# A mixture-of-experts layer stack: gather indices copied early, one gather waited for at a time, the second expert tile turned later

## The chip, the core and the metric

The kernel runs on one core of one Trainium2 chip. Its engines work side by side and meet only at semaphores: TensorE (PE; its weight loads are listed as PEld) multiplies and transposes, VectorE (DVE), ScalarE (ACT) and GpSimd (POOL) do element-wise work, SyncE (SP) issues transfers. DMAs are issued from the queues of SP, ACT and POOL. The metric is the time of one execution on the device in microseconds (us), lower is better.

## The reference

Two layers over 2048 tokens of width 1024. Only what matters here, in the reference's own terms (names shortened, layer 2 in words):

```python
# layer 1
q      = quantise(x, thresholds, deltas, zero_points)      # 8 buckets by magnitude
logits = q @ gate_w                                         # [2048, 8]
topv, topi = top_k(logits, 2)
w      = softmax(topv)
x1     = x + sum over the 2 chosen experts e of  w[e] * (q @ expert_w[e])     # expert_w: [8, 1024, 1024]
# layer 2: a dense product with adapters, then a clustered linear layer
y      = x1 @ w1.T + b1 + scale * (x1 @ A.T) @ B.T          # adapter chosen per batch row
dense  = y @ w2.T + b2
out    = x1 + where(token selected and row selected by the centroids' softmax, dense, 0)
```

All of it is float32.

## The kernel before, in words

Each core engine has its program written out by hand, in one function per engine; semaphores are waited for by hand too. The order is thus what the code says.

**Up to about 360 us** the input is quantised, the products of the second layer's weights are formed, and the logits are computed. Then VectorE sorts the 4096 (token, expert) pairs by expert into tiles of 128 rows (`toku`: which token stands in which row; `slotu`: where each token's two results will stand; `used`: the number of tiles). With this input there are 36 tiles: experts 0, 1 and 2 have one tile each, expert 3 has four, expert 4 one, expert 5 sixteen, expert 6 eleven, expert 7 one. Tiles 0, 1, 2 thus need three different weights in a row, and tile 3 a fourth.

**Expert stage, about 385 to 817 us.** For tile s:
- POOL gathers its 128 rows from `q_dram` into `tin` (`gather`, L515 to L523).
- TensorE transposes them in 8 steps into the PSUM tile `pst` (`turn_rows`, L1263 to L1267, semaphore `t_T`).
- The transposed tile is split in a high and a low part. For tiles 0 and 1, ScalarE writes the high part (`take_first`, L692, `t_hi`) and VectorE the low part straight out of `pst` (`lower_first`, L982 to L985, `t_lo`). From tile 2 on, ScalarE copies `pst` twice and POOL does the subtraction (`rest`, L529 to L533).
- TensorE multiplies: 8 chunks k of the contraction, 6 matmuls each, 48 in all (`multiply`, L1271 to L1294). Two chunks are a quarter; a quarter waits for its chunks of the expert's weights (`exp_lo`, L1287).
- `multiply(s)` also transposes the next tile s + 1. It does so before its own 48 matmuls, behind a wait for `t_lo` of its own tile (L1273 to L1277), which tells that `pst` has been read.
- ScalarE writes the result to `yout` and stores it to `y_dram` (`give`, L702 to L708).

**Expert weights.** There are two slots, one for even and one for odd experts. An expert has 8 chunks; of each the high part is written by a cast and the low part by a subtraction (`lower`, L978 to L980). Experts 0 and 1 lie in `raw0` and `raw1` when the stage begins; ScalarE makes their casts, VectorE their subtractions, in the order of L987 to L995: eight chunks of expert 0, `lower_first(0)`, two chunks of expert 1, `lower_first(1)`, six chunks of expert 1. From expert 2 on VectorE does both (`expert`, L997 to L1006, cast at L1004) from `stage`, a ring of four chunks that SP fills (`fetch`).

**Between the layers, about 817 to 844 us.** The merged weights of layer 2 come in from `m_dram` (L428) and are split by ScalarE (L772) and VectorE (`merged`, L1012 to L1016, L1018 and L1105). When the last result is stored, POOL gathers each token's two expert results from `y_dram`, `gring` (semaphore `ga_in`) and `tin` (`gb_in`), first for token tiles 0 and 1 (L564 to L569), then in a loop. A gather copies its column of indices to `idx` (L518), waits for that copy, and issues the indirect DMA (L521). VectorE adds them with their weights to x in two instructions (`total`, L1028 to L1038), TensorE transposes the sum (`turn_x1`, L1304) and starts layer 2.

**Layer 2, about 844 to 1079 us**, runs over eight pairs of token tiles (`pair`, L1333).

Of the kernel before, what the change touches and what calls it, by code (L numbers as in the profile page):

```python
# [61 lines left out]
CP = KC // PARTS  # L62
# [27 lines left out]
def build(nc, x, thresholds, deltas, zero_points, adapter, gate_w, expert_w, w1, b1, lora_a, lora_b,  # L90
# [5 lines left out]
    y_dram = scratch("y_dram", [MT * P, H], F32)  # L96
# [3 lines left out]
    with ExitStack() as ctx:  # L100
# [55 lines left out]
        idx = sb("idx", [P, 2, 2], U32)  # L156
        slotu = sb("slotu", [P, 2, NT], U32)
# [88 lines left out]
        idx_ready = sem("idx_ready")  # L246
# [6 lines left out]
        pick_seen = sem("pick_seen")  # L253
# [19 lines left out]
        gb_in = [sem(f"gb_in{i}") for i in range(2)]  # L273
# [46 lines left out]
        def if_rows(engine, count, s, sure):  # L320

            return nullcontext() if sure else engine.If(count > s)
# [144 lines left out]
        def _(pool):  # L467
# [47 lines left out]
            def gather(source, table, column, n, to, b, landed):  # L515

                copies[0] = copies[0] + 1
                nc.gpsimd.tensor_copy(idx[:, n, b:b + 1], table[:, column]).then_inc(idx_ready, 1)  # L518
                pool.wait_ge(idx_ready, copies[1] + copies[0])
                pool.sem_inc(idx_seen, 1)  # L520
                nc.gpsimd.indirect_dma_start(  # L521
                    out=to[:, b, :], out_offset=None, in_=source,
                    in_offset=bass.IndirectOffsetOnAxis(ap=idx[:, n, b:b + 1], axis=0)).then_inc(landed[b], 16)  # L523
# [37 lines left out]
            pool.wait_ge(ends_known, 1)  # L561
            all_of = [pool.value_load(stored[0:1, b:b + 1], min_val=8 * FULL, max_val=8 * MT + 8) for b in range(2)]
            for b in range(2):
                pool.wait_ge(y_store[b], all_of[b])  # L564
            pool.sem_inc(idx_seen, 1)
            copies[:] = [0, count]
            for b in range(2):
                for n, (to, landed) in enumerate(((gring, ga_in), (tin, gb_in))):
                    gather(y_dram, slotu[:, n, :], slice(b, b + 1), n, to, b, landed)  # L569
            with pool.Fori(1, NT // 2) as i:  # L570
                copies[:] = [4 * i, count]
                for b in range(2):
# [212 lines left out]
        def _(dve):  # L785
# [242 lines left out]
            def total(i, b, t):  # L1028

                dve.wait_ge(xc_in[b], 16 * i + 16)  # L1030
                dve.wait_ge(ga_in[b], 16 * i + 16)
                dve.wait_ge(gb_in[b], 16 * i + 16)
                at = (lambda n: wts[:, n, t:t + 1]) if isinstance(t, int) else (
                    lambda n: wts[:, n, bass.ds(t, 1)])
                chain(V.scalar_tensor_tensor(gring[:, b, :], gring[:, b, :], at(0), stage[:, b, :],
                                             ALU.mult, ALU.add))
                V.scalar_tensor_tensor(gring[:, b, :], tin[:, b, :], at(1), gring[:, b, :],
                                       ALU.mult, ALU.add).then_inc(x1_ready, 1)  # L1038

# [105 lines left out]
        def _(pe):  # L1145
# [117 lines left out]
            def turn_rows(nth, s, b):  # L1263
                pe.wait_ge(tin_in[b], 16 * nth)
                for k in range(KC):
                    last = nc.tensor.transpose(pst[:, k, :], tin[:, b, k * P:(k + 1) * P], ident[:, :])  # L1266
                last.then_inc(t_T, 1)  # L1267
# [2 lines left out]

            def multiply(s, b, nth, sure, ahead=True):  # L1271

                with if_rows(pe, count, s, sure):  # L1273
                    pe.wait_ge(t_lo, s + 1)
                if ahead:
                    with if_rows(pe, count, s + 1, sure):
                        turn_rows(nth, s + 1, 1 - b)  # L1277
                at = (lambda tab: tab[0:1, s:s + 1]) if isinstance(s, int) else (
                    lambda tab: tab[0:1, bass.ds(s, 1)])
                need = pe.value_load(at(mt_need), min_val=CP, max_val=E * KC)  # L1280
                base = pe.value_load(at(mt_par), min_val=0, max_val=SLOT1)
                with if_rows(pe, count, s, sure):
                    pe.wait_ge(y_out, s + 1)
                    pe.sem_inc(turn_seen, 1)
                    for k in range(KC):
                        if k % CP == 0:
                            pe.wait_ge(exp_lo, need + k)  # L1287
                        for sp_, mp in ((0, 0), (0, 1), (1, 0)):
                            for h in range(2):
                                last = mm(main[:, b, h * NB:(h + 1) * NB], split[:, b, sp_, k, :],  # L1290
                                          wslots[:, bass.ds(base + mp * WE + k * H + h * NB, NB)],
                                          k == 0 and (sp_, mp) == (0, 0), k == KC - 1 and (sp_, mp) == (1, 0))
                        if k % CP == CP - 1:
                            last.then_inc(tile_done, 1)  # L1294

            turn_rows(1, 0, 0)
            for first, end, sure in PAIRS:
                with pe.Fori(first, end) as i:
                    multiply(2 * i, 0, i + 1, sure)
                    multiply(2 * i + 1, 1, i + 2, sure)  # L1300
            multiply(MT - 1, 0, 0, False, ahead=False)
# [99 lines left out]
```

## Time and profile before

| | |
|---|---|
| median of 3 runs | 1081.73 us (1081.0 to 1081.83) |
| the profiled execution's own time | 1080.53 us |
| its span, first to last instruction | 1078.7 us |
| busy share PE, DVE, ACT, POOL | 84%, 54%, 44%, 19% |
| chain that ended last, by engine | PE 62%, DVE 26%, issue 5%, ACT 4%, DMA 2% |
| mean granted clock of TensorE | 0.908 of full speed |

The profile is one execution. Its page groups instructions by source line; the trace behind it gives single instructions in order of time ("timeline"), the chain of work that ended last, waits, and busy time in chosen stretches with TensorE's granted clock, which is 1.00 at 2.4 GHz and 0.50 at 1.2 GHz. What lies off the chain costs nothing until it comes onto it.

### The profile page before, as it was taken

Reading aid. Unit: us, or ns where it says so; the run is one execution under the profiler, and the core shown is the slowest. Engines: PE = TensorE matmul, PEld = TensorE weight load, DVE = VectorE, ACT = ScalarE, POOL = GpSimd, SP = SyncE. Lnnn points to the kernel's source line nnn. Section 1 sums busy time; section 2 is a strip of 40 time slices with the busy share of each in tenths; the row PEclk is TensorE's granted clock in tenths of the full one; section 3 lists DMA queues with packets and bytes.
Section 4 is the critical chain, followed back from the end, with each engine's and each line's share of the span. In section 5 each row is a group of like instructions: output and inputs, shape, how many; then the busy total and the mean of one; then the engine's idle time right before and its main releaser. Section 6 shows DMA issues by size and latency. Waiting matters only on the chain.

```text
span 1078.7 us, 13170 instructions
## 1 busy us (share of the span) xinstructions
PE 900.7 (84%) x4141; PEld 698.5 (65%) x4142; DVE 587.7 (54%) x572; ACT 471.8 (44%) x427; POOL 202.1 (19%) x200
## 2 busy tenths in 40 slices
PE   1298949949823269999999999999993899999997
PEld 1255525525523258788888888888882788778885
DVE  2779899999998799867000001500003455555553
ACT  6768899999994503222322222222223311222220
POOL 0000001010000023443232233323212212222200
PEclk9788969969955569999999999999997899999999
DMA  5443262222152528858222222622218344444420
GB/s 185 118 125 104 80 233 100 80 99 98 60 197 68 224 79 303 316 201 308 97 78 97 84 91 79 220 97 78 93 57 259 128 163 163 163 163 153 134 86 40
DMA packets 50487, 148.42 MB, mean 138 GB/s; under 512 B 15584, under 2 KB 15584, under 8 KB 50272
## 3 DMA queue, kind: packets, MB, share of 16 engines
q1 hardware_dynamic: 32320, 83.25, 22.8%
q0 software_dynamic: 12384, 45.98, 12.5%
q10 hardware_dynamic: 5760, 18.89, 4.4%
q8 instruction: 13, 0.21, 0.1%
q14 instruction: 10, 0.08, 0.0%
HBM read 106.32 MB, written 45.45 MB: 141 GB/s over the span
## 4 chain that ended last, share of the span: by engine, by line
PE 62%; DVE 26%; issue 5%; ACT 4%; DMA 2%; DVEq 1%; POOL 0%; ACTq 0%; POOLq 0%
PE main L1147 53%; DVE qrow L866 10%; DVE buckets L852 4%; PE psg L1147 3%; PE pst L1266 3%; DVE mask L847 2%; DVE wslots L979 2%; DVE wslots L1004 1%; PE pst L1307 1%; DVE qrow L862 1%; PE psl L1147 1%; ACT buckets L662 1%; DMA par<-n_L_cond_scaling_factors 1%; DVE gring L852 1%; DVE yout L852 1%
## 5 line engine op out<-in xcount | busy, mean ns | idle before, releaser
L1147 PE MATMUL main<-wslots,split 128*128 (+1 forms) x2496 | 587.0, 393 | 0.9 <-DVE wslots L979 0.9
L1147 PEld LDWEIGHTS main<-wslots,split 128*128 128x128 f32 x2496 | 464.9, 188 | 99.6 <-issue 4.6
L706 ACT COPY yout<-main 128x1024 f32<-128x1024 f32 x36 | 36.5, 1014 | 295.5 <-PE main L1147 295.5
L1004 DVE CAST wslots<-stage 128x1024 fp32r<-128x1024 f32 x48 | 46.1, 960 | 177.3 <-PE main L1147 174.9
L1147 PE MATMUL main<-raw,stage 128*128 128x512 f32 x288 | 132.0, 615 | 1.1 <-ACT raw L594 1.1
L532 POOL TENSOR_TENSOR split<-gring,split 128x1024 fp32r<-128x1024 f32 x34 | 83.2, 2448 | 251.3 <-ACT gring L700 251.3
L1147 PEld LDWEIGHTS main<-raw,stage 128*128 128x128 f32 x288 | 56.1, 199 | 67.2 <-issue 65.7
L866 DVE COPY_PREDICATED qrow<-mask,buckets 128x2048 f32<-128x2048 uint8 x40 | 99.0, 2474 | 0.7
L1015 DVE TENSOR_TENSOR wslots<-wslots 128x1088 fp32r<-128x1088 f32 x8 | 9.8, 1285 | 133.6 <-ACT wslots L772 133.6
L662 ACT ACTIVATE buckets<-xa,par 128x2048 int32<-128x2048 f32 x40 | 80.5, 2013 | 0.0
L666 ACT ACTIVATE buckets<-buckets,par 128x2048 f32<-128x2048 int32 x40 | 79.8, 2005 | 0.0
L1219 PE MATMUL pst<-ident,qrow 128*128 128x128 f32 x120 | 20.4, 326 | 63.9 <-DVE qrow L866 63.9
L979 DVE TENSOR_TENSOR wslots<-stage,wslots 128x1024 fp32r<-128x1024 f32 x48 | 65.1, 1355 | 1.7
L1219 PEld LDWEIGHTS pst<-ident,qrow 128*128 128x128 f32 x120 | 17.3, 176 | 64.3 <-DVE qrow L866 64.3
L852 DVE TENSOR_SCALAR buckets<-buckets,par 128x2048 f32<-128x2048 f32 x40 | 54.3, 1356 | 5.8 <-ACT buckets L666 5.8
L749 ACT CAST lowr<-stage 48x256 fp32r<-48x256 f32 x8 | 3.2, 402 | 107.2 <-DVE stage L1048 107.2
L1147 PEld LDWEIGHTS psl<-gw,qT 128*128 128x128 f32 x256 | 39.1, 238 | 13.1 <-ACT qT L611 9.9
L1266 PE MATMUL pst<-ident,tin 128*128 128x128 f32 x288 | 39.2, 281 | 9.9 <-DMA tin<-q_dram,idx 6.9
L1147 PE MATMUL psl<-gw,qT 128*128 128x8 f32 x256 | 38.9, 288 | 9.4 <-ACT qT L611 9.1
L699 ACT CAST split<-pst 128x1024 fp32r<-128x1024 f32 x34 | 34.5, 1016 | 27.7 <-ACT yout L706 23.9
L521 POOL DMA_INDIRECT tin<-q_dram,idx x36 | 40.9, 1137 | 29.9 <-POOL idx L518 28.3
L1266 PEld LDWEIGHTS pst<-ident,tin 128*128 128x128 f32 x288 | 34.9, 145 | 14.9 <-DMA tin<-q_dram,idx 7.1
(193 smaller groups left out, 893.5 us busy)
## 6 DMA issues: line engine op xcount, KB each, us to landing
stage<-in_L_ffn_expert_w SPq DMA_DIRECT2D x48, 512.0 KB, 5.2
y_dram<-yout ACTq DMA_DIRECT2D x36, 512.0 KB, 2.6
xa<-in_x SPq DMA_DIRECT2D x8, 1024.0 KB, 6.3
q_dram<-qrow SPq DMA_DIRECT2D x8, 1024.0 KB, 4.1
raw<-in_L_ffn_expert_w SPq DMA_DIRECT2D x16, 512.0 KB, 6.4
stage<-in_x SPq DMA_DIRECT2D x16, 512.0 KB, 5.2
out<-yout SPq DMA_DIRECT2D x16, 512.0 KB, 2.7
m_dram<-mev POOLq DMA_DIRECT2D x8, 544.0 KB, 3.0
```

The costliest lines, as they stand in the source:

```text
L521: nc.gpsimd.indirect_dma_start(out=to[:, b, :], out_offset=None, in_=source, in_offset=bass.IndirectOffsetOnAxis(ap=idx[:, n, b:b + 1], ax ...
L532: nc.gpsimd.tensor_tensor(split[:, b, 1, :, :], gring[:, b, :].rearrange("p (k i) -> p k i", k=KC), splitf[:, b, 0, :, :], ALU.subtract).t ...
L662: nc.scalar.activation(wide(bucket[g]).bitcast(I32), wide(xa[:, p % 2, :, :]), ACT.Copy, scale=by(par2[:, 1, :], g)).then_inc(steps_ready, 1)
L666: nc.scalar.activation(wide(bucket[g - 1]), wide(bucket[g - 1]).bitcast(I32), ACT.Copy, scale=by(par[:, 1, :], g - 1)).then_inc(scaled, 1)
L706: nc.scalar.copy(yout[:, b, :], main[:, b, :]).then_inc(y_out, 1)
L852: V.tensor_scalar(wide(bucket[g]), wide(bucket[g]), by(par2[:, 2, :], g), by(par2[:, 3, :], g), ALU.max, ALU.min).then_inc(clipped, 1)
L866: last = V.copy_predicated(row, wide(mask[:, g % 4, :, :]), wide(bucket[g]))
L979: V.tensor_tensor(expart(wslots, odd, 1)[:, c, :], whole, expart(wf, odd, 0)[:, c, :], ALU.subtract).then_inc(exp_lo, 1)
L1004: V.tensor_copy(expart(wslots, odd, 0)[:, c, :], stage[:, c % RING, :]).then_inc(exp_hi, 1)
L1147: return nc.tensor.matmul(o, l, r, start=start, stop=stop)
L1219: last = nc.tensor.transpose(main[:, 0, k * P:(k + 1) * P] if t == NT - 1 else pst[:, k, :], qrow[:, t // 2 % 2, t % 2, k * P:(k + 1) * P] ...
L1266: last = nc.tensor.transpose(pst[:, k, :], tin[:, b, k * P:(k + 1) * P], ident[:, :])
```

## The change

Three places are edited.

1. POOL copies the index columns of the first four gathers from `y_dram` ahead of the wait for the stores, waits for the four copies once, then waits for the stores and issues the four indirect DMAs in a row, with no copy between them.
2. In `total`, VectorE waits for the second gather (`gb_in`) behind the first of its two instructions instead of ahead of it; a semaphore increment stands between that wait and the second instruction.
3. In `multiply(0)` on TensorE, the transposition of tile 1 stands behind the first quarter (12 matmuls) of tile 0, no longer ahead of its matmuls. To do this the first two tiles are written out ahead of the loop.

```diff
@@ gpsimd
+            for b in range(2):
+                for n in range(2):
+                    nc.gpsimd.tensor_copy(idx[:, n, b:b + 1], slotu[:, n, b:b + 1]).then_inc(idx_ready, 1)
+            pool.wait_ge(idx_ready, count + 4)
             for b in range(2):
                 pool.wait_ge(y_store[b], all_of[b])
             pool.sem_inc(idx_seen, 1)
-            copies[:] = [0, count]
             for b in range(2):
                 for n, (to, landed) in enumerate(((gring, ga_in), (tin, gb_in))):
-                    gather(y_dram, slotu[:, n, :], slice(b, b + 1), n, to, b, landed)
+                    nc.gpsimd.indirect_dma_start(
+                        out=to[:, b, :], out_offset=None, in_=y_dram,
+                        in_offset=bass.IndirectOffsetOnAxis(ap=idx[:, n, b:b + 1], axis=0)).then_inc(landed[b], 16)
@@ vector, total
                 dve.wait_ge(ga_in[b], 16 * i + 16)
-                dve.wait_ge(gb_in[b], 16 * i + 16)
...
                 chain(V.scalar_tensor_tensor(gring[:, b, :], gring[:, b, :], at(0), stage[:, b, :],
                                              ALU.mult, ALU.add))
+                dve.wait_ge(gb_in[b], 16 * i + 16)
+                dve.sem_inc(pick_seen, 1)
@@ tensor, multiply
+                late = isinstance(s, int) and s == 0
                 with if_rows(pe, count, s, sure):
                     pe.wait_ge(t_lo, s + 1)
-                if ahead:
+                if ahead and not late:
                     with if_rows(pe, count, s + 1, sure):
                         turn_rows(nth, s + 1, 1 - b)
...
                         if k % CP == CP - 1:
                             last.then_inc(tile_done, 1)
+                        if late and k == CP - 1:
+                            turn_rows(nth, s + 1, 1 - b)
 
             turn_rows(1, 0, 0)
+            for b in range(2):
+                multiply(b, b, b + 1, True)
             for first, end, sure in PAIRS:
-                with pe.Fori(first, end) as i:
+                with pe.Fori(max(first, 1), end) as i:
```

TensorE's program at the start of the expert stage, before. The rows named `tin` are transpositions, those named `main` matmuls of tile 0; the loads read two table values for tile 0:

```order
L1266 MATMUL pst<-ident,tin 128x128 x7
L1298 UNCONDITIONAL_BRANCH
L1298 ISA
L1264 ISA [waits t_lo]
L1266 MATMUL pst<-ident,tin 128x128 [waits tin_in1]
L1266 MATMUL pst<-ident,tin 128x128 x7
L1280 ISA
L1280 TENSOR_LOAD mt_need
L1280 ISA x2
L1281 REGISTER_ALU
L1281 TENSOR_LOAD mt_par
L1281 ISA x2
```

And now, the same place up to the end of the first quarter of tile 0 (its matmuls cut to the first and the last rows; line numbers are those of the changed kernel):

```order
L1272 MATMUL pst<-ident,tin 128x128 x7
L1287 TENSOR_LOAD mt_need [waits t_lo]
L1287 ISA x2
L1288 TENSOR_LOAD mt_par
L1288 ISA x2
L1153 ISA [waits y_out,exp_lo]
L1153 MATMUL main<-wslots,split 128x512
...
L1153 MATMUL main<-wslots,split 128x512 x3
L1272 MATMUL pst<-ident,tin 128x128 [waits tin_in1]
L1272 MATMUL pst<-ident,tin 128x128 x7
L1294 REGISTER_ALU
```

Tile 1's transposition has moved behind the two loads and behind twelve matmuls.

POOL's program at the first gathers of expert results, before:

```order
L518 COPY idx<-slotu 128x1 [waits y_store0,y_store1]
L519 REGISTER_ALU
L521 DMA gring<-y_dram,idx 128x1024 [waits idx_ready]
L518 COPY idx<-slotu 128x1
L519 REGISTER_ALU
L521 DMA tin<-y_dram,idx 128x1024 [waits idx_ready]
```

These six rows stand twice there. Now:

```order
L565 COPY idx<-slotu 128x1 x4
L566 REGISTER_ALU
L572 DMA gring<-y_dram,idx 128x1024 [waits y_store1,idx_ready,y_store0]
L572 DMA tin<-y_dram,idx 128x1024
L572 DMA gring<-y_dram,idx 128x1024
L572 DMA tin<-y_dram,idx 128x1024
```

The copies stand ahead of the wait for the stores, and the four DMAs are one behind the other.

## Rows read from the trace of the kernel before

**Rows 1.** Timeline, start of the expert stage: start, us, engine, line, what, [idle before <-releaser]

```profile
388.74 1.22 DVE L984 TENSOR_TENSOR split<-pst,split 128x1024 fp32r<-128x1024 f32 x1
390.10 1.97 PE L1266 MATMUL pst<-ident,tin 128*128 128x128 f32 x8 [3.01 <-DVE split L984]
391.99 12.34 PE L1147 MATMUL main<-wslots,split 128*128 x48
393.14 1.23 DVE L984 TENSOR_TENSOR split<-pst,split 128x1024 fp32r<-128x1024 f32 x1 [0.92 <-ACT split L694]
394.29 6.89 DVE L979 TENSOR_TENSOR wslots<-raw,wslots 128x1024 fp32r<-128x1024 f32 x6
404.17 1.04 PE L1266 MATMUL pst<-ident,tin 128*128 128x128 f32 x8
404.96 11.17 PE L1147 MATMUL main<-wslots,split 128*128 x48
```

**Rows 2.** Lines 1280 and 1284 on TensorE's sequencer, 389.5 to 392 us: durations in ns, starts

```profile
L1280 PEldq TENSOR_LOAD <-mt_need x1: 321/321/321, 390.2 to 390.2; - x1
L1284 PEldq EVENT_SEMAPHORE  x1: 51/51/51, 391.7 to 391.7; - x1
```

**Rows 3.** Line 1004 on VectorE, 394.2 to 437.9 us: ns min/median/max

```profile
L1004 DVE CAST wslots<-stage x16: 685/688/2885, 401.1 to 435.8; 128x1024 fp32r<-128x1024 f32 x16
```

**Rows 4.** Timeline, weights and matmuls of tile 3

```profile
419.87 2.54 POOL L532 TENSOR_TENSOR split<-gring,split 128x1024 fp32r<-128x1024 f32 x1 [6.33 <-ACT gring L700]
420.07 2.88 DVE L1004 CAST wslots<-stage 128x1024 fp32r<-128x1024 f32 x1
428.54 8.45 PE L1147 MATMUL main<-wslots,split 128*128 x36
430.45 1.23 DVE L979 TENSOR_TENSOR wslots<-stage,wslots 128x1024 fp32r<-128x1024 f32 x1
436.56 1.22 DVE L979 TENSOR_TENSOR wslots<-stage,wslots 128x1024 fp32r<-128x1024 f32 x1
437.92 2.99 PE L1147 MATMUL main<-wslots,split 128*128 x12 [0.93 <-DVE wslots L979]
```

**Rows 5.** The page's costliest group: busy, mean ns | idle before, what ended it

```profile
L1147 PE MATMUL main<-wslots,split 128*128 (+1 forms) x2496 | 587.0, 393 | 0.9 <-DVE wslots L979 0.9
```

**Rows 6.** Stretches, TensorE: us, PE busy (instructions), granted clock, DMA share, GB/s

```profile
394.00:395.00 1.00, 1.00 (x5) 0.76 0.51 66
436.00:438.00 2.00, 1.07 (x6) 1.00 0.54 162
845.00:846.00 1.00, 1.00 (x6) 0.98 0.93 365
1074.00:1075.00 1.00, 0.00 (x0) 0.50 0.00 0
```

**Rows 7.** TensorE's waits from 843 us to the end: us, times, longest

```profile
PE main L1147 <- DVE stage L1123: 3.0, 1, 3.0
```

**Rows 8.** Timeline, between the layers

```profile
821.62 7.30 DVE L1015 TENSOR_TENSOR wslots<-wslots 128x1088 fp32r<-128x1088 f32 x6 [133.62 <-ACT wslots L772]
824.29 1.07 POOL L518 COPY idx<-slotu 128x1 uint32<-128x1 uint32 x1 [22.89 <-DMA y_dram<-yout]
826.18 1.18 POOL L521 DMA_INDIRECT gring<-y_dram,idx  x1 [0.82 <-POOL idx L518]
828.57 1.20 POOL L521 DMA_INDIRECT tin<-y_dram,idx  x1 [0.81 <-POOL idx L518]
832.74 0.96 POOL L521 DMA_INDIRECT tin<-y_dram,idx  x1 [0.81 <-POOL idx L518]
833.08 1.28 DVE L1035 SCALAR_TENSOR_TENSOR gring<-gring,wts,stage 128x1024 f32<-128x1024 f32 x1 [4.08 <-DMA tin<-y_dram,idx]
835.74 1.97 PE L1307 MATMUL pst<-ident,gring 128*128 128x128 f32 x8 [18.49 <-DVE gring L1037]
841.97 1.97 PE L1307 MATMUL pst<-ident,gring 128*128 128x128 f32 x8 [4.26 <-DVE split L1042]
```

**Rows 9.** Line 521, 815 to 850 us, eight gathers

```profile
DMA to landing us min/median/max: 4.2/4.6/5.3
```

## The prediction, made before the changed kernel was run

> **What bounds the kernel now.** I read the page's groups first, then the waits of TensorE, then the timeline at the two places that the diff touches. From the start of the expert stage TensorE is the bound nearly everywhere: the 2496 matmuls of that stage waited for 0.9 us in all, and it was one wait, for VectorE's weights [rows 5], in front of the last quarter of tile 3 at 437.92 [rows 4]. From 843 us on TensorE waited once, for 3.0 us in the tail [rows 7]. Two stretches are not TensorE's: the head of the expert stage, where VectorE prepares weights chunk by chunk, and 817 to 844 us, where the chain goes through store, gathers and VectorE. All three edits lie in these two stretches. What the reader is to see in the first is that the chain does not turn to TensorE when its matmuls start at 391.99; it stays with VectorE until 437.92, because tiles 0 to 3 use up four experts' weights faster than VectorE makes them.
>
> **The first expert tile (edit 3).** The edit takes a transposition of 1.97 us [rows 1] from in front of tile 0. Two things become late.
>
> First, TensorE gains little. The table loads ran beside that transposition, from 390.2 to 391.7 [rows 2], and the first matmul came at 391.99. They now stand alone behind the same wait for `t_lo`, so the first matmul comes at about 391.6, 0.4 earlier and not 1.97.
>
> Second, tile 1's transposition is what VectorE's queue waits for. VectorE already sat idle 0.92 us in front of its split of tile 1 at 393.14 [rows 1]; behind it in the queue stand six chunks of expert 1, all of expert 2 and all of expert 3. Now twelve matmuls go first. At full clock one takes 11.17 / 48 = 0.233 us [rows 1], at half 0.465. The clock rose at about 394.4 (0.76 is the mean of that microsecond [rows 6]), 4.3 us after the transposition at 390.10; at the other cold start it rose at 845.0, 3.0 us after 841.97 [rows 6, 8]. If it rises 4.3 us after 391.6, nine of the twelve are slow: 4.2 + 0.7 = 4.9 us, and tile 1 is transposed at 396.5. A rise after 3.0 us gives 395.9, no rise in time 391.6 + 5.6 = 397.2. The transposition takes 1.04 at full clock and 1.97 at half [rows 1]. From its start to VectorE's split were 393.14 - 390.10 = 3.04 us with a slow one, so 2.1 with a fast one. VectorE starts the split at 396.5 + 2.1 = 398.6, **5.5 us later** than before. The ends are 395.9 + 2.1 = 398.0 (4.9 later) and 397.2 + 3.0 = 400.2 (7.1 later). I take 5.5, since the rise 4.3 us after the start is the row of this very place.
>
> Does this delay reach tile 3? VectorE has no wait left to hide it in: after 394.29 its sixteen casts run at a median of 0.688 us one behind the other [rows 1, 3], and the only long ones are three collisions with POOL's subtraction, such as 2.88 us from 420.07 beside POOL's from 419.87 [rows 4]. Tiles 2, 3 and 4 cause these three, before as now, so they cost the same. The Trainium skill, page "SBUF — State Buffer", section "SBUF: two separate sides", has VectorE and GpSimd share a port pair as an exclusive lock in which the loser fully blocks; the cast of 2.88 us against 0.688 agrees. So the last chunk of expert 3 is ready at 437.79 + 5.5 = 443.3, and TensorE starts the last quarter of tile 3 there instead of at 437.92. TensorE itself is only some 1.5 us later by then (0.4 earlier, nine slow matmuls where there were five, one transposition inside), so this is a wait: **+5.5 us on the path**, between 4.9 and 7.1. Tiles 0 to 2 don't feel it: expert 1's last chunk comes at 401.2 + 5.5 = 406.7, before tile 1's last quarter.
>
> **The clock in that wait.** The third quarter of tile 3 needs the chunk that ended at 430.45 + 1.23 = 431.7, now 437.2; its 12 matmuls take 2.8 us, to 440.0. The last quarter comes at 443.3, so TensorE is idle 3.3 us in one piece, where it was idle 0.93. After 0.93 the clock stood at 1.00 [rows 6]; after most of the 3.0 us wait of the tail it was at 0.50 [rows 6, 7]. I expect it to fall. A fall costs half of the slow time that follows, 3.0 to 4.3 us by the two cold starts, so 1.5 to 2.15, say **+1.8 us**.
>
> **The gathers (edits 1 and 2).** The last store is seen at 824.29. Then came the copy (1.07), a wait (0.82), the first gather at 826.18, again copy and wait, and the second at 828.57 [rows 8]. The copies now lie behind the last work of POOL in the expert stage, where POOL waited 22.89 us; they cost nothing there. The first gather starts at about 824.4, the second one issue time (1.18) later at 825.6, the third at 826.8, the fourth at 828.0. VectorE began its first addition at 833.08, 4.5 us after the second gather's start [rows 8]; landing takes 4.2 to 5.3 us [rows 9]. The first gather lands at 828.9, the second at 830.1. VectorE is busy with the merged weights until 828.9 [rows 8]. With edit 2 it adds the first at 829.05 and the second from 830.35 to 831.65, where it now ends at 835.7. Edit 1 alone would give 830.15 and 832.8. Landings of 5.3 us would give 832.2, and the least possible is VectorE's own end, 828.9 + 2.6 = 831.5. The gain is **3.9 us**, between 3.3 and 4.1, of which edit 2 has about 1. From there to the second transposition at 841.97 everything was VectorE and TensorE work in a row, and the third and fourth gathers land by 833.3, ahead of the second pair of additions (834.3), so the gain goes on to layer 2, where TensorE waits for nothing. The increments added in the loop are 0.05 us on VectorE, which is not the bound there.
>
> **Sum.** 5.5 + 1.8 - 3.9 = **+3.4 us**. Against the profiled execution: 1080.53 + 3.4 = 1083.9. The median of the runs is 1081.73, 1.2 higher, so I forecast 1085.1. A difference under about 0.2% (2.2 us) can't be told from none.
>
> **The rivals.**
> - *The clock holds in the wait of tile 3.* For it: the 0.93 us wait left it at 1.00, and matmuls stand close by on both sides. Against it: the tail. Then +5.5 - 3.9 = +1.6 (0.8 to 3.2), 1083.3.
> - *VectorE makes up the delay, and the kernel gets faster.* If it was paced between 394 and 437 by something other than its own work, chiefly SP's fills of the ring, a later start would be caught up. Against it: casts and subtractions follow each other without a wait. With all of it caught up, -0.4 - 3.9 = -4.3: 1077.4. It decides the sign once less than 3.9 us of the delay reaches 437.8 with no fall of the clock, and makes a measurable gain below 1.7.
> - *The gathers don't come earlier as fully as they are issued.* Beside VectorE's subtractions a gather's issue took 1.18 to 1.20 instead of 0.96 [rows 8], and four in a row have never been seen in this trace. If each of the first two waited for one VectorE instruction (7.30 / 6 = 1.2 us), the second would start at 828.1 and land at 832.5 to 833.4: a gain of 1.0 to 1.9, say 1.5, so +5.8: 1087.5. The same page's box on a GpSimd-issued DMA (descriptors can't be written while VectorE holds the shared pair) is the rule that speaks for this; the 1.18 against 0.96 shows only a fifth of a microsecond of it.
>
> **How the numbers follow.** Forecast 0.60, clock holds 0.22, delay made up 0.08, gathers slow 0.10. Above +2.2 us lie the forecast, the slow gathers and a quarter of the clock's case: slower 0.75. The rest of that case is within 0.2%: 0.17. Faster 0.08. The range goes from the low part of the clock's case (+0.5, 1082.2) to the long delay with the dearer fall and the small gain (7.1 + 2.15 - 3.3 = +6.0) or slow gathers, 1087.8.
>
> **What would show it.** In the profile after: first matmul of tile 0 near 391.6 and twelve of them ahead of tile 1's transposition; VectorE idle in front of its second split 6.4 us instead of 0.92; a wait of TensorE for VectorE's weights of about 3.3 us in front of the last quarter of tile 3, which ends 5.5 us later than 437.92; clock 0.50 behind it for some 3 to 4 us. Relative to the last store, the first gather at once, the others 1.2 us apart, and TensorE's first transposition of layer 2 7.5 us behind the store instead of 11.5. I am wrong if VectorE's delay shrinks on its way to tile 3, if the clock stays up, or if the landings stretch.

## The result and the profile after

The changed kernel takes 1087.01 us in the median (16 runs, 1082.99 to 1089.28) against 1081.15 of the kernel before (16 runs, 1077.48 to 1082.63): 1.0048 times as long, 95% interval 1.0036 to 1.0059, so **slower by about 5.2 us** (3.9 to 6.4). The forecast was +3.4 us and 1085.1. The profiled execution has a span of 1085.4 us against 1078.7.

The start of the expert stage after the change, timeline as in [rows 1] (TensorE's line 1266 is now 1272, line 1147 is 1153; VectorE's line 984 is now 989, line 979 is 984, line 1004 is 1009):

```profile
386.25 1.97 PE L1272 MATMUL pst<-ident,tin 128*128 128x128 f32 x8 [6.95 <-DMA tin<-q_dram,idx]
...
389.80 1.22 DVE L989 TENSOR_TENSOR split<-pst,split 128x1024 fp32r<-128x1024 f32 x1
...
392.72 5.48 PE L1153 MATMUL main<-wslots,split 128*128 x12 [4.51 <-DVE wslots L984]
398.00 1.44 PE L1272 MATMUL pst<-ident,tin 128*128 128x128 f32 x8
399.20 8.46 PE L1153 MATMUL main<-wslots,split 128*128 x36
...
400.52 1.23 DVE L989 TENSOR_TENSOR split<-pst,split 128x1024 fp32r<-128x1024 f32 x1 [7.23 <-ACT split L699]
...
401.67 6.89 DVE L984 TENSOR_TENSOR wslots<-raw,wslots 128x1024 fp32r<-128x1024 f32 x6
```

VectorE is idle 7.23 us ahead of its second split, where it was idle 0.92. Its first split began 1.06 us later in this execution (389.80 against 388.74), so twelve matmuls and a transposition now cost VectorE 400.52 - 393.14 - 1.06 = 6.3 us. The first matmul gained 0.3 (392.72 - 391.99 - 1.06 = -0.33).

Tile 3, the rows that answer to [rows 4]: its second and its third quarter now wait (0.71 and 2.90 us), where only the fourth did.

```profile
432.23 3.03 PE L1153 MATMUL main<-wslots,split 128*128 x12
...
435.97 3.01 PE L1153 MATMUL main<-wslots,split 128*128 x12 [0.71 <-DVE wslots L984]
436.44 2.17 DVE L1009 CAST wslots<-stage 128x1024 fp32r<-128x1024 f32 x1 [0.62 <-DMA stage<-in_L_ffn_expert_w]
...
441.88 7.38 PE L1153 MATMUL main<-wslots,split 128*128 x24 [2.90 <-DVE wslots L984]
...
444.24 1.23 DVE L984 TENSOR_TENSOR wslots<-stage,wslots 128x1024 fp32r<-128x1024 f32 x1
...
449.10 1.04 PE L1272 MATMUL pst<-ident,tin 128*128 128x128 f32 x8
```

The row of 444.24 is the last chunk of expert 3 (445.47), that of 449.10 the transposition of tile 4. Between the two lie 3.63 us; before, it was 440.75 - 437.78 = 2.97.

The group of the page that answers to [rows 5]; 8.1 us of waiting instead of 0.9, 4.5 of it the first matmul of the stage, which was preceded by the transposition before:

```profile
L1153 PE MATMUL main<-wslots,split 128*128 (+1 forms) x2496 | 591.7, 395 | 8.1 <-DVE wslots L984 8.1
```

Stretches of TensorE around that wait (columns as in [rows 6]):

```profile
440.00:442.00 2.00, 0.12 (x1) 1.00 0.50 182
442.00:444.00 2.00, 2.00 (x8) 0.80 0.99 389
444.00:446.00 2.00, 2.00 (x6) 0.50 0.84 303
446.00:448.00 2.00, 2.00 (x9) 0.85 0.95 350
```

The granted clock fell to 0.50 behind the 2.90 us wait, at about 443.2, and was back at 1.00 before 448.

Between the layers, the rows that answer to [rows 8]; line 572 issues the gathers:

```profile
830.00 7.30 DVE L1020 TENSOR_TENSOR wslots<-wslots 128x1088 fp32r<-128x1088 f32 x6 [133.62 <-ACT wslots L777]
...
832.56 1.99 POOL L572 DMA_INDIRECT gring<-y_dram,idx  x1 [22.33 <-DMA y_dram<-yout]
834.85 2.08 POOL L572 DMA_INDIRECT tin<-y_dram,idx  x1 [0.30 <-issue]
...
837.23 0.94 POOL L572 DMA_INDIRECT gring<-y_dram,idx  x1 [0.30 <-issue]
...
837.84 1.28 DVE L1039 SCALAR_TENSOR_TENSOR gring<-gring,wts,stage 128x1024 f32<-128x1024 f32 x1 [0.46 <-DMA gring<-y_dram,idx]
838.47 1.47 POOL L572 DMA_INDIRECT tin<-y_dram,idx  x1 [0.31 <-issue]
840.34 1.28 DVE L1043 SCALAR_TENSOR_TENSOR gring<-tin,wts,gring 128x1024 f32<-128x1024 f32 x1 [1.22 <-DMA tin<-y_dram,idx]
...
841.68 1.97 PE L1318 MATMUL pst<-ident,gring 128*128 128x128 f32 x8 [16.05 <-DVE gring L1043]
```

The landing times of the four gathers in that stretch, which answer to [rows 9] (median 4.6 before):

```profile
DMA to landing us min/median/max: 5.2/5.3/5.8
```

The chain of work through the last store tells when it landed, which the timeline doesn't. Before:

```profile
818.64 5.49 DMA y_dram<-yout
...
824.31 1.06 POOL idx L518
```

And after:

```profile
827.02 4.62 DMA y_dram<-yout
...
831.78 0.78 issue
832.56 1.23 POOL gring L572
```

The store landed at 824.13 before and at 831.64 after. Before, POOL's copy started 0.2 us behind that. Now the first gather starts 0.92 us behind it: 0.78 us of "issue" stand in front of the gather though no copy does. Then the first gather is issued for 1.99 us and the second for 2.08, while VectorE works on the merged weights (to 837.3), and VectorE can add the second one 5.49 us after its issue began, where that took 4.51 before (833.08 - 828.57). From the store's landing to layer 2's first transposition are 10.04 us instead of 11.61, so **1.6 us are gained, where 3.9 were forecast**.

**Where the time went, by stage.** Five moments cut each profiled execution in stages: the start of tile 0's transposition, the start of tile 4's, the issue of the last store to `y_dram`, its landing, and the start of layer 2's first transposition. This table, worked out from the timelines and chains of all profiled executions, is what the experiments below are read by.

```
kernel               tile 0 to 4   tile 0 to store   store to landed   landed to layer 2
before                   55.63          433.52              5.49             11.61
after                    62.85          440.77              4.62             10.04
turn_only                62.90          440.79              4.57             11.49
turn_first_chunk         60.51          438.40              5.62             11.53
turn_filled              61.39          439.32              5.61             11.59
unroll_only              55.88          433.80              3.96             11.77
gathers_only             55.31          433.20              5.29             10.23
copies_only              55.82          433.74              6.20             11.00
second_wait_only         55.74          433.63              4.53             10.07
gathers_quiet            55.91          433.83              5.54              9.16
after_split_last         55.33          433.22              5.11              9.56
gathers_split_last       55.82          433.75              4.75              9.76
four_loads               54.35          432.27              4.12              9.35
loads_only               55.70          433.63              4.15             11.83
```

The recorded expectations below count from POOL's first instruction behind the store ("seen"). That is 0.2 us behind the landing without edit 1 and 0.9 us behind it with edit 1, so a comparison from there gives edit 1 some 0.8 us too much.

The change costs 62.85 - 55.63 = 7.2 us in the first four tiles, and all of it stays to the last store (440.77 - 433.52 = 7.25). It gains 1.6 between the store's landing and layer 2. Three things vary outside the change: the store took 3.96 to 6.20 us to land, in no order that follows the edits (4.62 in the changed kernel, 0.9 less than before); the head of the program, which no kernel here changes, ended at 385.1 to 386.8 in these executions; and the first matmuls of layer 2 differ by a microsecond with the moment at which the clock rises.

### The profile page after: what moved, and what is told of

The parts are those of the page before. It is cut to its first block, busy times and chain, and to the rows that moved or that the text cites. A ratio compares the mean times of both kernels' runs of the same rounds, so it can differ in the third digit from the quotient of the medians.

```text
span 1085.4 us, 13171 instructions
## 1 busy us (share of the span) xinstructions
PE 905.3 (83%) x4141; PEld 701.0 (65%) x4142; DVE 588.0 (54%) x572; ACT 471.7 (43%) x427; POOL 205.2 (19%) x200
## 4 chain that ended last, share of the span: by engine, by line
PE 63%; DVE 26%; issue 4%; ACT 4%; DMA 2%; DVEq 0%; ACTq 0%; POOL 0%; POOLq 0%; SPq 0%
PE main L1153 54%; DVE qrow L871 10%; DVE buckets L857 4%; PE psg L1153 3%; PE pst L1272 3%; DVE mask L852 2%; DVE wslots L984 2%; PE pst L1318 1%; DVE qrow L867 1%; DVE wslots L1009 1%; PE psl L1153 1%; DMA par<-n_L_cond_scaling_factors 1%; ACT buckets L667 1%; DVE gring L857 1%; DVE yout L857 1%
## 5 line engine op out<-in xcount | busy, mean ns | idle before, releaser
L532 POOL TENSOR_TENSOR split<-gring,split 128x1024 fp32r<-128x1024 f32 x34 | 84.9, 2496 | 249.5 <-ACT gring L705 249.5
L521 POOL DMA_INDIRECT tin<-q_dram,idx x36 | 41.5, 1153 | 29.9 <-POOL idx L518 28.3
```

The source lines that it names most:

```text
L521: nc.gpsimd.indirect_dma_start(out=to[:, b, :], out_offset=None, in_=source, in_offset=bass.IndirectOffsetOnAxis(ap=idx[:, n, b:b + 1], ax ...
L532: nc.gpsimd.tensor_tensor(split[:, b, 1, :, :], gring[:, b, :].rearrange("p (k i) -> p k i", k=KC), splitf[:, b, 0, :, :], ALU.subtract).t ...
```

## The experiments

Each time is against the kernel before on the same chip; a difference of 0.1% is 1.1 us. Single executions of one kernel spread over 2.5 to 8 us, so a ratio near one says little, and the stage table is read beside it. The table has one execution of each kernel: in those that leave tile 1's transposition where it was, the first stage went from 54.35 to 55.91 us.

**gathers_only**: edits 1 and 2 without edit 3, that is, the change with this put back:

```diff
-                if ahead and not late:
+                if ahead:
...
-                        if late and k == CP - 1:
-                            turn_rows(nth, s + 1, 1 - b)
```

> Edits 1 and 2 alone, the transposition of tile 1 where it was. From the change's trace: the stretch from the last store's issue to TensorE's first transposition of layer 2 shrank from 835.74 - 818.64 = 17.1 us to 841.68 - 827.02 = 14.7 us, so 2.4 us faster than before. By the prediction's own sum it would be 3.9 us faster. If the two edits cost something elsewhere, less than 2.

Measured: 0.9989 (0.9978 to 1.0), 1.2 us faster, at most 2.4. In its trace 10.23 us lie between the store's landing and layer 2 against 11.61, a gain of 1.4. So the two edits gain, but a third of what the prediction's sum had.

**turn_only**: edit 3 without edits 1 and 2.

```diff
-                if ahead:
+                late = isinstance(s, int) and s == 0
+                if ahead and not late:
...
+                        if late and k == CP - 1:
+                            turn_rows(nth, s + 1, 1 - b)
...
+            for b in range(2):
+                multiply(b, b, b + 1, True)
             for first, end, sure in PAIRS:
-                with pe.Fori(first, end) as i:
+                with pe.Fori(max(first, 1), end) as i:
```

> Edit 3 alone. Theory 1 (VectorE's split of tile 1 is held up, and all its weight work behind it): about 7 us slower than before, with VectorE idle about 7 us ahead of its second split and TensorE waiting about 3.6 us in tile 3, the granted clock at 0.50 behind it. Theory 2 (the first two tiles written out ahead of the loop are what costs): also slower, but without these waits. By the prediction's sum 5.5 + 1.8 = 7.3 slower.

Measured: 1.0059 (1.0043 to 1.0074), 6.4 us slower. Tile 0 to tile 4 takes 62.90 us, as in the changed kernel to 0.05. Timeline of the stage's start and of tile 3:

```profile
392.60 4.67 PE L1147 MATMUL main<-wslots,split 128*128 x12 [4.42 <-DVE wslots L979]
397.10 1.04 PE L1266 MATMUL pst<-ident,tin 128*128 128x128 f32 x8
...
399.22 1.23 DVE L984 TENSOR_TENSOR split<-pst,split 128x1024 fp32r<-128x1024 f32 x1 [5.97 <-ACT split L694]
...
431.08 3.03 PE L1147 MATMUL main<-wslots,split 128*128 x12
...
438.08 11.19 PE L1147 MATMUL main<-wslots,split 128*128 x36 [3.97 <-DVE wslots L979]
...
444.17 1.22 DVE L979 TENSOR_TENSOR wslots<-stage,wslots 128x1024 fp32r<-128x1024 f32 x1
```

The wait of tile 3 stands at another quarter here, ahead of the second, and is one of 3.97 us; 36 matmuls behind it took 11.19 us, where 48 take 11.17 at full clock. The loss is edit 3's alone.

**unroll_only**: the first two tiles written out ahead of the loop as in edit 3, tile 1's transposition left where it was.

```diff
             turn_rows(1, 0, 0)
+            for b in range(2):
+                multiply(b, b, b + 1, True)
             for first, end, sure in PAIRS:
-                with pe.Fori(first, end) as i:
+                with pe.Fori(max(first, 1), end) as i:
```

> The first two tiles written out ahead of TensorE's loop, as in edit 3, but with tile 1's transposition where it was before. If VectorE's held-up queue is the whole cost of edit 3: no difference from before, 55.3 to 55.9 us from the first tile's transposition to the fifth's, as in all runs without edit 3. If the written-out code costs something by itself: a part of the 7.3 us shows.

Measured: 1.0003 (0.9991 to 1.0015), 55.88 us from tile 0 to tile 4. The written-out code costs nothing that shows.

**turn_first_chunk**: edit 3, with the transposition behind 6 matmuls instead of 12. Against turn_only:

```diff
-                        if late and k == CP - 1:
+                        if late and k == 0:
```

> Edit 3 alone, but with tile 1's transposition behind the first chunk (6 matmuls) of tile 0 instead of behind two chunks (12). If VectorE's delay is what goes onto the path: six slow matmuls less, 2.3 to 2.8 us less delay of VectorE's second split, so about 3.5 to 4 slower than before instead of 6.4. If the cost is in the written-out tiles: as edit 3 alone.

Measured: 1.0048 (1.003 to 1.0066); in the stage 60.51 us, 2.4 less than edit 3 alone and 4.9 more than before. VectorE's second split:

```profile
392.19 2.92 PE L1147 MATMUL main<-wslots,split 128*128 x6 [4.41 <-DVE wslots L979]
...
397.13 1.23 DVE L984 TENSOR_TENSOR split<-pst,split 128x1024 fp32r<-128x1024 f32 x1 [4.27 <-ACT split L694]
```

VectorE waits 4.27 us instead of 5.97, that is 1.7 less, the last chunk of expert 3 is ready 2.2 us sooner (56.93 us behind tile 0's transposition against 59.18), and the stage shortens by 2.4. The cost follows the number of matmuls put in front. The delay is not passed on unchanged: in turn_only it was 5.0 us at VectorE's split and 6.5 at the last chunk, here 3.3 and 4.3. Between the two lie VectorE's collisions with POOL and its waits for the ring, which differ from trace to trace.

**after_split_last**: the changed kernel with one line more. This takes away what makes VectorE wait, its order, not the work:

```diff
-                if c == 1:
+                if c == KC - 1:
                     lower_first(1)
```

> The changed kernel with one more edit: VectorE splits tile 1 behind all eight chunks of expert 1 instead of behind the second, so that its queue has 7 us of work before it needs tile 1's transposition. Theory 1: the delay of edit 3 is gone, VectorE is idle under 1 us ahead of the split, no long wait in tile 3; what stays is TensorE's own lateness of 0.5 to 1.5 us and the gathers' gain of 2.4: 1 to 2.5 us faster than before. Theory 2 (written-out tiles): still 4 to 6 us slower than before.

Measured: 0.9991 (0.9977 to 1.0005), no difference from the kernel before that is clear of noise, and 55.33 us from tile 0 to tile 4. Tile 1 is transposed as late as in the changed kernel, and VectorE no longer cares:

```profile
391.23 9.15 DVE L984 TENSOR_TENSOR wslots<-raw,wslots 128x1024 fp32r<-128x1024 f32 x8
393.00 4.54 PE L1153 MATMUL main<-wslots,split 128*128 x12 [4.54 <-DVE wslots L984]
397.38 1.03 PE L1272 MATMUL pst<-ident,tin 128*128 128x128 f32 x8
...
400.31 1.21 DVE L989 TENSOR_TENSOR split<-pst,split 128x1024 fp32r<-128x1024 f32 x1
```

Eight chunks run in one piece from 391.23 and the split follows at once. The whole 7.2 us are gone with one line of order on VectorE. This settles the cause of the loss.

**turn_filled**: edit 3 alone, with tiles 0 to 3 written out and twelve matmuls of no use in tile 3. Beside edit 3 (not shown here) and the longer written-out part:

```diff
+                        if isinstance(s, int) and s == 3 and k == 2:
+                            for f in range(12):
+                                mm(psl[:, :], split[:, b, 0, 0, :], ath[:, 0, 0:4, :], True, True)
```

> Edit 3 alone, with tiles 0 to 3 written out and twelve matmuls of no use (into a PSUM tile that nothing reads then, 2.8 us at full clock) ahead of the second quarter of tile 3, where TensorE otherwise waits 3.6 to 4.1 us in all. The output is the same. If the fall of the granted clock is a cost of its own: the clock stays at 1.00 through tile 3 and the kernel is 1.5 to 2.0 us faster than edit 3 alone, about 5 slower than before. If the fall costs nothing on top of the wait: as edit 3 alone, about 6.4 us slower than before, or a little more.

Measured: 1.0062 (1.0041 to 1.0083), so by the ratio no gain over edit 3 alone; the intervals are 3.4 and 4.5 us wide and can't tell 1.5. In the stage 61.39 us against 62.90, 1.5 less. The clock stood at 1.00 all through tile 3, though there was more work in it (TensorE's stretches, and the last chunk of expert 3):

```profile
434.00:436.00 2.00, 2.00 (x11) 1.00 0.96 369
438.00:440.00 2.00, 1.77 (x8) 1.00 0.63 258
440.00:442.00 2.00, 0.81 (x4) 1.00 0.80 272
```

```profile
443.55 1.22 DVE L979 TENSOR_TENSOR wslots<-stage,wslots 128x1024 fp32r<-128x1024 f32 x1
```

Only half of the 1.5 us is the clock's. The last chunk was ready 58.41 us behind tile 0's transposition (444.77 - 386.36) and in turn_only 59.18 (445.39 - 386.21), so 0.8 us came from VectorE, for which the added matmuls give no reason. From the last chunk to tile 4's transposition were 2.98 us here, 2.97 in the kernel before, 3.72 in turn_only and 3.63 in the changed kernel. By these distances the fall of the clock cost 0.7 us: the other slow matmuls ran while TensorE would have waited for the last chunk anyway.

**copies_only**: edit 1 alone.

```diff
+                for n in range(2):
+                    nc.gpsimd.tensor_copy(idx[:, n, b:b + 1], slotu[:, n, b:b + 1]).then_inc(idx_ready, 1)
+            pool.wait_ge(idx_ready, count + 4)
+            for b in range(2):
                 pool.wait_ge(y_store[b], all_of[b])
...
-                    gather(y_dram, slotu[:, n, :], slice(b, b + 1), n, to, b, landed)
+                    nc.gpsimd.indirect_dma_start(
```

> Edit 1 alone. By the prediction's sum 3 us faster than before. By what the changed kernel's trace shows (second gather issued for 2.08 us instead of 1.2, landing only 1.2 us behind the first addition's end), the second gather lands about 0.5 to 1.5 us earlier than before, so 0.5 to 1.5 faster.

Measured: 1.0005 (0.9992 to 1.0018), nothing that shows. From the store's landing to layer 2 it took 11.00 us, 0.6 less than before, and the store landed 6.20 us after its issue, the latest of all. A gain of 0.6 us can't be told from none by these runs. Both additions started only when the second gather was there:

```profile
829.14 2.08 POOL L572 DMA_INDIRECT tin<-y_dram,idx  x1 [0.31 <-issue]
...
834.65 1.28 DVE L1040 SCALAR_TENSOR_TENSOR gring<-gring,wts,stage 128x1024 f32<-128x1024 f32 x1 [4.18 <-DMA tin<-y_dram,idx]
```

**second_wait_only**: edit 2 alone.

```diff
-                dve.wait_ge(gb_in[b], 16 * i + 16)
...
+                dve.wait_ge(gb_in[b], 16 * i + 16)
+                dve.sem_inc(pick_seen, 1)
                 V.scalar_tensor_tensor(gring[:, b, :], tin[:, b, :], at(1), gring[:, b, :],
```

> Edit 2 alone. By the prediction the first sum's second half can start as soon as the second gather lands, so the first half of 1.28 us is hidden: 1 to 1.3 us less from the last store being seen to TensorE's first transposition of layer 2 (11.4 us in the runs without edits 1 and 2), and about 1 us faster. If the first gather lands too late to leave room for it: nothing.

Measured: 1.0007 (0.9997 to 1.0017), no gain. From the store's landing to layer 2 it took 10.07 us, 1.5 less, a little more than expected, and it was given back one step later. VectorE's next pair of additions:

```profile
837.33 1.28 DVE L1034 SCALAR_TENSOR_TENSOR gring<-gring,wts,stage 128x1024 f32<-128x1024 f32 x1
...
840.70 1.28 DVE L1038 SCALAR_TENSOR_TENSOR gring<-tin,wts,gring 128x1024 f32<-128x1024 f32 x1 [2.09 <-DMA tin<-y_dram,idx]
```

The first addition, now earlier, ran while POOL was issuing the third gather (issued for 1.73 us instead of 0.96, at 831.59), the fourth started at 834.33, 6.37 us before VectorE could add it, and the second token tile waited 2.09 us for it. From layer 2's first transposition to its second are 8.1 us here and 6.2 in the kernel before. With edit 1 as well, which brings the fourth gather forward, the second distance is 6.2 again (gathers_only) and edit 2 keeps its gain. To layer 2's second transposition gathers_only took 1.4 us less than before, edit 1 alone 0.8 less, and edit 2 alone 0.3 more.

**gathers_quiet**: edits 1 and 2, with four of VectorE's merged chunks ahead of the first sum and four behind it, where six and two were:

```diff
-            for k in range(KC // 2 + 2):
+            for k in range(KC // 2):
                 merged(k)
...
-            for k in range(KC // 2 + 2, KC):
+            for k in range(KC // 2, KC):
                 merged(k)
```

> Edits 1 and 2, with four merged chunks on VectorE ahead of the first sum and four behind it (six and two before), so that VectorE is done while the second gather is issued. If VectorE's work is what stretches the issue of a gather from 0.94 to 2.08 us: the part of the second gather's issue that lies behind VectorE's last chunk runs at the short time, it takes 1.0 to 1.5 us and lands about 1 us earlier. If four gathers in a row are what stretches it: 2.08 us again. The time of the whole gets worse either way, since two chunks of 1.22 us then stand in front of the second sum: 0.5 to 2 us slower than edits 1 and 2.

Measured: 1.0009 (0.9994 to 1.0023), by the two ratios 2 us slower than edits 1 and 2, as the two displaced chunks would have it. The first gather still started beside VectorE's last chunk, the other three behind it:

```profile
823.30 4.90 DVE L1020 TENSOR_TENSOR wslots<-wslots 128x1088 fp32r<-128x1088 f32 x4 [133.62 <-ACT wslots L777]
826.78 1.06 POOL L572 DMA_INDIRECT gring<-y_dram,idx  x1 [23.26 <-DMA y_dram<-yout]
828.15 0.94 POOL L572 DMA_INDIRECT tin<-y_dram,idx  x1 [0.30 <-issue]
...
832.21 1.28 DVE L1039 SCALAR_TENSOR_TENSOR gring<-gring,wts,stage 128x1024 f32<-128x1024 f32 x1 [3.93 <-DMA gring<-y_dram,idx]
```

The second gather is issued in 0.94 us and not in 2.08: it is VectorE's work that stretches it, not the four in a row. But the first took 1.06 us beside the same work, where it took 1.29 to 1.99 in the other versions, so not every issue is stretched alike. The landing did not get better (5.2 to 6.0 us in this trace), so it isn't the long issue that makes the landing long.

**gathers_split_last**: edits 1 and 2, tile 1's transposition where it was, and `lower_first(1)` behind all of expert 1's chunks. Against gathers_only:

```diff
-                if c == 1:
+                if c == KC - 1:
                     lower_first(1)
```

> Edits 1 and 2, the transposition of tile 1 where it was, and VectorE's split of tile 1 behind all eight chunks of expert 1. Theory 1: VectorE's 0.92 us of waiting ahead of that split is filled with its own work, and the 0.93 us wait of TensorE in tile 3 goes with it, so about 0.9 us faster than edits 1 and 2 alone, some 3.3 us faster than before. Theory 2: the same as edits 1 and 2 alone.

Measured: 0.9972 (0.9957 to 0.9987), 3.0 us faster than before. By the stage table this can't be put down to the split: tile 0 to 4 took 55.82 us, and TensorE still waited 1.0 us for weights in tile 3. VectorE's 0.92 us of waiting did go, but TensorE gained nothing by it. The intervals of this ratio and of gathers_only's (0.9989, 0.9978 to 1.0) overlap.

**four_loads**: the same with four loads of the merged weights in flight instead of two. Against gathers_split_last:

```diff
-        m_in = [sem(f"m_in{i}") for i in range(2)]
+        m_in = [sem(f"m_in{i}") for i in range(4)]
...
-                if k >= 2:
-                    sp.wait_ge(m_in[k % 2], 16 * (k // 2))
+                if k >= 4:
+                    sp.wait_ge(m_in[k % 4], 16 * (k // 4))
...
-                act.wait_ge(m_in[k % 2], 16 * (k // 2 + 1))
+                act.wait_ge(m_in[k % 4], 16 * (k // 4 + 1))
```

> The fastest version so far (edits 1 and 2, tile 1's split behind all of expert 1) with four instead of two loads of the merged weights in flight, so that they are through before the gathers start. If it is these loads beside them that stretch a gather's landing from 4.4 to 5.3 us: landings of 4.3 to 4.6, 0.8 us less from store seen to layer 2, and the store itself seen earlier; 1 to 2 us faster than that version. If not: as that version, 0.28% faster than before.

Measured: 0.9954 (0.9936 to 0.9972), 5.0 us faster than before, the fastest version. The last load is now issued at 815.1 us, 2.5 us ahead of the last store, where it came at 822.9 before, 4.3 us behind it, and the first addition starts the moment VectorE is free. The first four gathers landed in 4.3 to 5.5 us, median 5.3:

```profile
822.56 1.29 POOL L572 DMA_INDIRECT gring<-y_dram,idx  x1 [21.82 <-DMA y_dram<-yout]
824.16 2.07 POOL L572 DMA_INDIRECT tin<-y_dram,idx  x1 [0.30 <-issue]
...
827.86 1.21 DVE L1039 SCALAR_TENSOR_TENSOR gring<-gring,wts,stage 128x1024 f32<-128x1024 f32 x1
829.66 1.28 DVE L1043 SCALAR_TENSOR_TENSOR gring<-tin,wts,gring 128x1024 f32<-128x1024 f32 x1 [0.60 <-DMA tin<-y_dram,idx]
```

The second gather is waited for 0.60 us instead of 1.2 to 1.5. That the loads stretched the landings is not shown; the median is that of the changed kernel. Of this trace's time 1.3 us less than before lie in the first stage (54.35 us), which has nothing to do with loads that come 400 us later, 1.4 less in the store's landing, and 2.3 less between landing and layer 2, so a part of the 5.0 us may be luck of these runs.

**loads_only**: the kernel before with the diff of four_loads and nothing else.

> The kernel before with four instead of two loads of the merged weights in flight, nothing else. The fastest version had 0.46% less than before with this, 0.28% without it. If the extra loads in flight help by themselves: 1 to 2.5 us faster than before, most of it in the store being seen earlier and the gathers landing earlier. If they help only where the gathers are issued early: no difference.

Measured: 1.0003 (0.9988 to 1.0018). The store landed after 4.15 us, but from there to layer 2 it took 11.83, and the whole gained nothing. By itself the edit is worth nothing; what it adds beside the others is open.

## Why the prediction was right, and where it was wrong

The sign, the place and the mechanism of the loss were right: 1087.01 us lies in the range, and the kernel is slower because VectorE waits for tile 1. Of the sizes, two were off and cancelled, and the gathers' gain was more than twice too large.

- *TensorE gains 0.4 us, not 1.97, at its first matmul.* It gained 0.33.
- *VectorE's second split comes 5.5 us later (4.9 to 7.1).* It came 6.3 later. The clock rose at about 398.8 (it is 0.59 in the mean from 398 to 399), 6.1 us after the first matmul, not 4.3; twelve matmuls then took 5.3 us. In the trace of edit 3 alone they took 4.5, VectorE waited 5.97 instead of 7.23, and its split came 5.0 later.
- *VectorE has no wait in which to hide the delay.* Right in its effect: last chunk of expert 3 at 445.5, against 437.8 before, later by 6.6 when the 1.1 us of the later start are taken off. The reading was not exact: before, VectorE stood idle 0.63 and 0.90 us ahead of two of the sixteen casts, and after 0.41 and 0.62, so the idle time changed little and hid nothing. The order experiment confirms the queue as the cause.
- *The last quarter of tile 3 waits 3.3 us, and the clock falls.* It waited 2.90 us, but at the third quarter, since the collision with POOL's subtraction fell on another chunk. The clock fell. The two terms together were 5.5 + 1.8 = 7.3 us and the stage lost 7.2, but that they agree is luck: the last chunk came 6.6 us later, and the fall cost 0.7, since the distance from the last chunk to tile 4's transposition grew from 2.97 to 3.63. The forecast put the slow matmuls behind the wait for the last chunk, where all of their slowness counts; they came ahead of it, where TensorE had to wait for that chunk in any case.
- *The gathers gain 3.9 us (3.3 to 4.1).* **This is the term that was mis-sized.** The change's trace gained 1.6 us from the store's landing to layer 2, the two edits alone 1.4 in their trace and 1.2 in the ratio (0 to 2.4). The lower bound of 3.3 was too high. Three steps of the sum were too short. It let the first gather start 0.3 us behind the landing, taking the 0.82 us in front of a gather [rows 8] for the wait for the copy; with the copy gone the gather still started 0.92 behind the landing. It let the second gather start 1.2 us behind the first; it was 2.3, an issue of 1.99 us and 0.30 between. And it took 4.5 us for the second landing, which took 5.5. These make 2.7 us; the gain fell short by 2.3, since the forecast's second gather landed a little before it was needed. Stretched landings were among the signs of being wrong that the prediction named. The rival of the slow gathers named 1.5 us of gain and 1087.5 us, and it was given a chance of 0.10; it came nearest. Its mechanism held for the second gather's issue: beside VectorE's work it took 2.07 or 2.08 us in every version with edit 1, and 0.94 in gathers_quiet without that work. The row of 1.18 against 0.96, on which I put it aside, was of a gather that came behind a copy and a wait. The other two steps it did not name. The Trainium skill, page "SBUF — State Buffer", section "SBUF: two separate sides", has GpSimd unable to write a DMA's descriptors while VectorE runs an instruction in a two-port mode. That the second issue is 0.94 us without VectorE's work and 2.08 beside it agrees in direction; the first issue of 1.06 us beside the same work does not fit a full stop, and no run here shows whether VectorE's subtractions of two inputs are such instructions.
- *Edit 2 is worth about 1 us.* Not alone: it was given back at the next sum. Together with edit 1 it was, by 11.00 against 10.23 us, about 0.8.
- *Readings and sums.* The 2496 matmuls of [rows 5] are not all of the expert stage: 36 tiles have 1728, and 768 are layer 2's; the one wait of 0.9 us is the expert stage's all the same. The case in which the clock holds was given 0.8 to 3.2 us, but with its smallest gain its upper end is 7.1 - 3.3 = 3.8.

In sum: +7.3 - 3.9 was forecast, +7.2 - 1.6 = +5.6 happened in the trace. The ratio's +5.2 (3.9 to 6.4) agrees.

Left open: why the store takes between 4.0 and 6.2 us to land; why the second gather, issued early, takes 5.3 to 6.4 us until VectorE can add it (4.5 to 4.7 in most versions without edit 1, but 5.5 in unroll_only too; that gathers issued closer together slow each other down is a possible reason that no run tested); what the 0.8 us in front of the first gather are; and what the extra loads in flight do in the fastest version.

## What to carry to other kernels

Moving work later on one engine delays everybody who waits for it: look up who consumes the result, and what stands behind that wait in the consumer's queue. Here 2 us in front of TensorE cost 7 us because VectorE's in-order queue held all later weights behind a split that nobody needed for another 7 us; reordering the consumer's queue undid it for free. When a DMA is issued by GpSimd, see what VectorE does in those microseconds before counting with the short issue time.

## What the runs showed that I had not expected

- The issue of a gather by GpSimd, one behind the other, beside VectorE's subtractions took 1.1 to 2.1 us, and 0.94 us with VectorE idle.
- The gather behind the store's wait started 0.92 us behind the landing in the changed kernel, 0.78 of it before the issue itself, though nothing was left to copy. A stage that begins at an engine's first instruction begins at another moment when that instruction changes; begin it at what the engine waited for.
- One wait of 2.9 us was enough for the granted clock to fall from 1.00 to 0.50 in the middle of dense matmuls; with waits of 1.42 and 0.71 us in turn_filled it stayed at 1.00.
- Edit 2 alone brought layer 2's first transposition 1.5 us forward and lost all of it by the second, for which the fourth gather came too late.
